# Queries' second products by heads on ACT, the own weighings between the last maxima, one mask matmul per bank

## The chip, the cores and the metric

One core of a Trainium2 chip runs the kernel. The time is that of one execution on the device, in microseconds (us). The kernel before took 374.38 us as the median of three runs (374.15 to 376.06).

PE is the matrix engine (PEld its weight loads), DVE the vector engine, ACT the scalar engine, POOL GpSimd, and SP the engine that issues the DMAs. Each works through its own instructions in order, and they wait for each other by semaphores.

## What is computed

An image batch of 8 x 16 x 16 x 32 passes through three pairs of blocks with residual sums. The change lies in the second one, an attention between the 16 channels' images of a batch, whose keys and queries are made in the frequency domain:

```python
k = fno_layer(tokens_norm, key_w, key_skip_w, key_skip_b, (Hs, Ws))
q = fno_layer(tokens_norm, query_w, query_skip_w, query_skip_b, (Hs, Ws))
v = fno_layer(tokens_norm, value_w, value_skip_w, value_skip_b, (H, W))
scale = jnp.sqrt(jnp.asarray(kf.shape[-1], jnp.float32)) * TEMPERATURE
dprod = jax.nn.softmax(jnp.einsum('bhtd,bhsd->bhts', qf, kf) / scale, axis=-1)
attn = jnp.einsum('bhts,bhsd->bhtd', dprod, vf)
attn = fno_layer(attn, proj_w, proj_skip_w, proj_skip_b, (H, W))
```

There are 16 heads. Behind it come two "mixers" (products with whole 512 x 512 matrices and norms), a linear attention, a convolution with 16 spectral filters (STU), a third attention and a mixture of experts.

## The kernel before

Everything stays on the chip; 128 partitions hold 8 batches x 16 tokens. PSUM is one tensor `ps` of eight banks of 512 columns. What matters here runs from about 50 to 120 us of the span.

**Products.** The spectrum of the tokens lies in `xkq`, three parts of 128 x 128. For keys and queries each part is multiplied by a weight per partition and head, which makes three tables of 128 x 2048: `k1, k2, k3` and `q1, q2, q3`. DVE makes `k1`, `k2`, `q1` and `q2` (`products`, L1508, one instruction a table); ACT makes `k3` and `q3` (`third_products`, L717, one instruction a head, 16 a table). PE turns them into keys and queries: for each of four groups of four heads three products with `kq_inv` (L1017), first the four groups of keys into banks 4 to 7, then the queries into banks 0 to 3. It waits for DVE's tables by `prod_dve`, for ACT's by `prod_act`. ACT copies the groups out: keys (L729), then queries (L732). ACT's order is: `k3`, copies of the spectra onto heads (L725), `q3`, keys, queries.

**Weighing.** The value and projection weights are applied to the spectra `xheads` before the softmax is known. DVE does it in units of two batches: for units 0 to 3 "other" products (L1525, L1526), "own" products (L1529) and a sum (L1533); for units 4 to 7 first the other products, then four own products in place (L1529). Each finished unit counts `weighed` up.

**Scores.** For each of 16 heads PE first writes the mask of the batches into a 128 x 128 piece of a bank (`mask1`, in fp32r, L1028), then adds the product of queries and keys (fp32, two passes, L1029). After four heads a bank is done (`s1_ps`). Into the same banks, 4 to 7, the keys came before.

**Softmax and weighted sum.** DVE works out a small bias (`dc_bias`, L1553 and L1554), takes the maxima over the columns of each bank (L1559, four times), a maximum over heads' tokens (L1561) and subtracts it (L1562); ACT takes the exponential (L735); DVE sums, inverts and multiplies (L1564 to L1566); PE transposes the result (L1050); DVE places it in `pT` (L1571); PE makes the weighted sum (L1060, 24 products of two passes). The second of its two waits is for all eight `weighed`. ACT copies the sum to `mT` (L744), PE transposes it (L1070), and the way back to the image follows (L1076). `dc_bias` is used once, in the copy of these transposes (L1576).

**What runs in between.** PE makes the chosen STU matrices (L1035) behind the scores. POOL clears `mdiag` (L583), which lies over the keys and queries, once all eight units are weighed and all four banks of scores are done; then it makes `phis` (L587 to L589). ACT copies the chosen matrices onto the diagonal blocks of `mdiag` (L741, four copies), before `mT` in its order. The first STU kernels on PE (L1044) need `mdiag` and `phis` and stand between the weighted sum and the transposes of `mT`. SP loads the first mixer's matrix (four DMAs) when all units are weighed, the second one's when the weighted sum is done (L460); the mixers' products are L1089.

**Fillers.** `keep_clock(bank, times, wide)` (L881) issues matmuls whose results nobody reads, where PE would otherwise have nothing to do: 512 columns wide by default, each two passes.

Of the kernel before, what the change touches and what calls it, by code (L numbers as in the profile page):

```python
# [6 lines left out]
P = 128  # L7
B, TT, HH, C = 8, 16, 16, 32
N = TT * HH
# [3 lines left out]
HEADS1 = 16  # L13
# [220 lines left out]
ALU = mybir.AluOpType  # L234
ACT = mybir.ActivationFunctionType
AX_X = mybir.AxisListType.X
# [33 lines left out]
def build(nc, dram, widths, out):  # L270
    ctx = ExitStack()
    with ctx:
# [8 lines left out]
        def sem(name):  # L281
            if name not in sems:
                sems[name] = ctx.enter_context(nc.semaphore(name))
            return sems[name]
# [6 lines left out]
        ps = ctx.enter_context(nc.psum_tensor("ps", [P, 8, 512], F32))  # L291
        pack, col = {}, {}
# [55 lines left out]
        xkq = sb("xkq", P, 3, P)  # L348
        tile2 = lambda a, *n: arena2[:, a:a + int(np.prod(n))]
        by_head = lambda t: t.rearrange("p (h n) -> p h n", h=HEADS1)  # L350
        ksb, qsb, k2, q2 = (by_head(tile2(n * HEADS1 * P, HEADS1 * P)) for n in range(4))

        k1, k3, q1, q3 = (by_head(tile(n * HEADS1 * P, HEADS1 * P)) for n in range(4))
# [18 lines left out]
        wq1, wq2 = sb("wq1", P, HEADS1), sb("wq2", P, HEADS1)  # L372
# [7 lines left out]
        dc_tmp, dc_bias = sb("dc_tmp", P, HEADS1), sb("dc_bias", P, 2)  # L380
# [15 lines left out]
        mask1 = sb22("mask1", P, 2, P)  # L396
# [237 lines left out]
        def _(act):  # L634
# [64 lines left out]
            for kind in range(4):  # L699
                act.wait_ge(sem("w_ps"), kind + 1)  # L700
                for half in range(2):
                    ins = nc.scalar.copy((w_own, w_other)[kind // 2][half][:, kind % 2 * NPAIR:(kind % 2 + 1) * NPAIR],
                                         ps[:, KIND_BANKS[kind], half * NPAIR:(half + 1) * NPAIR])
# [11 lines left out]
            def third_products(dst, w, heads):  # L715
                for h in heads:
                    nc.scalar.activation(dst[:, h, :], xkq[:, 2, :], ACT.Copy, scale=w[:, h:h + 1]).then_inc(sem("prod_act"), 1)  # L717
# [5 lines left out]
            for b in range(B):  # L723
                act.wait_ge(sem("xheads_ps"), b + 1)
                nc.scalar.copy(xheads[:, b].rearrange("p r f -> p (r f)"), ps[:, SPECTRA_BANKS[b], :]).then_inc(sem("xheads"), 1)  # L725
            third_products(q3, wq2, range(HEADS1))
            for g in range(4):
                act.wait_ge(sem("k_ps"), g + 1)
                nc.scalar.copy(ksb[:, 4 * g:4 * g + 4, :].rearrange("p h n -> p (h n)"), ps[:, 4 + g, :]).then_inc(sem("k_ready"), 1)  # L729
            for g in range(4):  # L730
                act.wait_ge(sem("q_ps"), g + 1)
                nc.scalar.activation(qsb[:, 4 * g:4 * g + 4, :].rearrange("p h n -> p (h n)"), ps[:, g, :], ACT.Copy,  # L732
                                     scale=float(QH * QW) ** -0.5).then_inc(sem("q_ready"), 1)
# [19 lines left out]
            for steps in STU_STEPS[0:3]:  # L753
# [11 lines left out]
                                 scale=col["key_sign"]).then_inc(sem("g3_high"), 1)  # L765
# [21 lines left out]
            for g in (1, 3):  # L787
# [3 lines left out]
                                     scale=col["first_out"]).then_inc(sem("zT_act"), 1)  # L791
# [63 lines left out]
        def _(pe):  # L855
            mm, tp = nc.tensor.matmul, nc.tensor.transpose
# [21 lines left out]
            def keep_clock(bank, times, wide=4 * P):  # L878

                for _ in range(times):  # L880
                    mm(ps[:, bank, 0:wide], ident, inv[:, 0, 0:wide], start=True, stop=True)  # L881
# [52 lines left out]
            for a in range(2):  # L934
# [5 lines left out]
                for k in range(2):  # L940
                    for q in range(4):
                        b = 4 * a + q
                        ins = mm(ps[32 * q:32 * q + 32, a, 0:N], hx[:, 2 * b + k, :], alpha[:, b, k, :],
                                 start=(k == 0), stop=(k == 1), tile_position=(0, 32 * q))
# [65 lines left out]
            for n, (bank, first, second, third, name) in enumerate(((4, k1, k2, k3, "k_ps"), (0, q1, q2, q3, "q_ps"))):  # L1010
                pe.wait_ge(sem("xheads"), 4 * n + 4)
                pe.wait_ge(sem("prod_dve"), n + 1)
                for g in range(4):
                    for m, product in ((0, first), (0, second), (1, third)):
                        if m:
                            pe.wait_ge(sem("prod_act"), n * HEADS1 + 4 * g + 4)
                        ins = mm(ps[:, bank + g, :], kq_inv[:, m, :], product[:, 4 * g:4 * g + 4, :].rearrange("p h n -> p (h n)"),  # L1017
                                 start=(product is first), stop=(m == 1))
                    ins.then_inc(sem(name), 1)
            for g in range(4):  # L1020
                pe.wait_ge(sem("k_ready"), g + 1)
                pe.wait_ge(sem("q_ready"), g + 1)

                if g == 0:
                    pe.wait_ge(sem("uT_high"), 2)
                for h in range(4 * g, 4 * g + 4):
                    at = ps[:, 4 + g, (h % 4) * P:(h % 4 + 1) * P]
                    mm(at, mask1[:, 0, :], mask1[:, 1, :], start=True, stop=False)  # L1028
                    ins = mm(at, qsb[:, h, :], ksb[:, h, :], start=False, stop=True)  # L1029
                ins.then_inc(sem("s1_ps"), 1)  # L1030

            pe.wait_ge(sem("mphi_in"), 16)
# [11 lines left out]
                        ins = mm(ps[:, 4 + i % 4, (e % 2) * N:(e % 2 + 1) * N], mdiag[:, e, :], phis[:, :], start=True, stop=True)  # L1044
                    ins.then_inc(sem("hker_ps"), 1)

            keep_clock(3, 4)
            pe.wait_ge(sem("prob_ready"), 1)
            for half in range(2):
                ins = tp(ps[:, 4, half * P:(half + 1) * P], pc[:, 8 * half:8 * half + 8, :].rearrange("p h t -> p (h t)"), ident)  # L1050
# [310 lines left out]
        def _(dve):  # L1361
# [3 lines left out]
            def link(ins):  # L1365
                chain[0] += 1
                ins.then_inc(sem("dve_chain"), 1)
                dve.wait_ge(sem("dve_chain"), chain[0])
# [138 lines left out]
            def products(n, w, dst):  # L1507
                return V.tensor_tensor(dst[:, :, :], xkq[:, n, :].unsqueeze(1).to_broadcast([P, HEADS1, P]),  # L1508
                                       w.unsqueeze(2).to_broadcast([P, HEADS1, P]), ALU.mult)
# [2 lines left out]
            products(1, col["key6"][:, HEADS1:2 * HEADS1], k2).then_inc(sem("prod_dve"), 1)  # L1512
            dve.wait_ge(sem("xtok_high"), 1)
            V.tensor_tensor(xtok[:, 1], ps[:, 2, :], xtok[:, 0], ALU.subtract).then_inc(sem("xtok"), 1)
            products(0, wq1[:, :], q1)
            products(1, col["query6"][:, HEADS1:2 * HEADS1], q2).then_inc(sem("prod_dve"), 1)

            dve.wait_ge(sem("w_ready"), 4)
            over_two = lambda w: w.unsqueeze(1).to_broadcast([P, 2, w.shape[1]])
# [25 lines left out]
            dve.wait_ge(sem("weighed"), 4)  # L1545
            for n in range(5, B):
                other_product(n, turned[n - 4]).then_inc(sem("turned_products"), 1)
            for n in range(4, B):
                dve.wait_ge(sem("turned_products"), n - 3)
                own_product(n, two(n)).then_inc(sem("weighed"), 1)  # L1550

            dve.wait_ge(sem("u_ready"), 1)
            link(V.tensor_reduce(dc_bias[:, 0:1], dc_tmp[:, :], AX_X, ALU.add))  # L1553
            link(V.tensor_scalar(dc_bias[:, 1:2], dc_bias[:, 0:1], col["proj_skip_b"], col["dc_row"], ALU.add, ALU.mult))  # L1554
            for g in range(4):

                r = slice(4 * g, 4 * g + 4)
                dve.wait_ge(sem("s1_ps"), g + 1)
                link(V.tensor_reduce(pc[:, r, :], ps[:, 4 + g, :].rearrange("p (h b t) -> p h t b", h=4, t=TT), AX_X, ALU.max))  # L1559
            over_t = lambda t: t[:, :].unsqueeze(2).to_broadcast([P, HEADS1, TT])  # L1560
            link(V.tensor_reduce(negmax1[:, :], pc[:, :, :], AX_X, ALU.max, negate=True))  # L1561
            V.tensor_tensor(pc[:, :, :], pc[:, :, :], over_t(negmax1), ALU.add).then_inc(sem("s1_less_max"), 1)  # L1562
            dve.wait_ge(sem("prob_exp"), 1)
            link(V.tensor_reduce(rowsum1[:, :], pc[:, :, :], AX_X, ALU.add))  # L1564
            link(V.reciprocal(recip1[:, :], rowsum1[:, :]))
# [3 lines left out]
            for odd in range(2):  # L1569

                ins = V.tensor_copy(pT[:, :, odd, :].rearrange("p a (q u t) -> p a q u t", u=2, t=TT)[:, :, :, odd, :],  # L1571
                                    ps[:, 4, 0:2 * P].rearrange("p (a q u t) -> p a q u t", a=2, u=2, t=TT)[:, :, :, odd, :])
            ins.then_inc(sem("probT"), 1)
            dve.wait_ge(sem("specT_ps"), 1)
            V.tensor_copy(spec[:, 1, :], ps[:, 2, P:2 * P])
            V.tensor_scalar(spec[:, 0, :], ps[:, 2, 0:P], dc_bias[:, 1:2], None, ALU.add).then_inc(sem("specT_dve"), 1)  # L1576
# [262 lines left out]
```

## Time and profile before

| | |
|---|---|
| median of three runs | 374.38 us |
| the profiled execution | 373.70 us |
| its span, first to last instruction | 371.9 us |
| mean granted clock of PE | 0.978 |
| PE busy | 337.8 us (91%) |
| DVE busy | 255.1 us (69%) |
| ACT busy | 177.2 us (48%) |
| POOL busy | 92.1 us (25%) |

The span lies 1.8 us under the time of its execution; the rest is before the first and after the last instruction. A busy PE can be a PE that works on fillers, and the share of an engine is a mean over stages with different limits, so the stage from 50 to 120 us has to be read for itself: first the chain of waits (what ended last, followed back), then the time line of each engine (start, duration, line, operation, output and input, count, and in brackets the idle time before it with what ended it). The granted clock is told as a share of full speed: 1.00 and 0.50 are the two levels, what lies between is a mean over a stretch.

### The profile page before, as it was taken

To read this page: it belongs to the slowest core of one execution; us is meant where nothing else is said; L and a number is where in the kernel's file an instruction comes from. 1 tells how busy PE (TensorE), PEld (TensorE's weight loads), DVE (VectorE), ACT (ScalarE), POOL (GpSimd) and SP (SyncE) were. 2 spreads that over 40 slices of the span, in tenths; PEclk is the share of its full clock that TensorE was granted. 3 is DMA by queue.
4 is the path that set the end of the run, shared out by engine and by line. 5 is a ranking of instruction groups with operands and counts; after the bars stand their busy time and mean duration, and the time that the engine had idled before them with its cause. 6 is when DMAs were issued, how large, how long until landed. Compare 5 with 4: busy or idle time off the path is not lost.

```text
span 371.9 us, 7403 instructions
## 1 busy us (share of the span) xinstructions
PE 337.8 (91%) x2993; PEld 195.9 (53%) x2993; DVE 255.1 (69%) x511; ACT 177.2 (48%) x368; POOL 92.1 (25%) x166
## 2 busy tenths in 40 slices
PE   4969789999999999899999999999999999998880
PEld 2454255456465666357955555555555555554370
DVE  4785759998154486400065789999989899864967
ACT  2576269522464531000023467766776776664240
POOL 3876069705120100000000001121112112125206
PEclk9988999999999999999989999999999999999996
DMA  7900010001220000000000000000000000000000
GB/s 246 415 2 3 0 31 2 0 0 46 83 96 1 2 4 3 0 0 2 0 2 2 0 3 2 2 3 2 2 2 3 2 3 2 2 1 2 0 2 29
DMA packets 5046, 9.27 MB, mean 25 GB/s; under 512 B 2322, under 2 KB 2962, under 8 KB 4626
## 3 DMA queue, kind: packets, MB, share of 16 engines
q1 hardware_dynamic: 5012, 8.79, 6.7%
q8 instruction: 24, 0.39, 0.4%
q14 instruction: 10, 0.08, 0.1%
HBM read 8.51 MB, written 0.54 MB: 24 GB/s over the span
## 4 chain that ended last, share of the span: by engine, by line
PE 63%; DVE 25%; POOL 4%; ACT 2%; issue 2%; DMA 1%; SPq 0%; DVEq 0%; POOLq 0%; ACTq 0%
PE ps L1202 17%; PE ps L1223 9%; PE ps L1175 8%; PE ps L881 4%; PE ps L1214 3%; PE ps L1208 2%; DVE arena L1508 2%; PE ps L1044 2%; PE ps L1089 2%; PE ps L1196 2%; POOL arena L629 2%; PE ps L1060 1%; DVE wT L1451 1%; DVE negm L1690 1%; PE ps L1234 1%
## 5 line engine op out<-in xcount | busy, mean ns | idle before, releaser
L1690 DVE TENSOR_REDUCE negm<-ps 128x2 f32<-128x512 f32 x128 | 85.4, 675 | 15.7 <-PE ps L1202 14.5
L806 ACT ACTIVATE probT<-ps 128x512 f32<-128x512 f32 x128 | 69.5, 594 | 40.7 <-PE ps L1208 40.7
L1208 PE MATMUL ps<-zmax,wq 32*128 32x256 f32 x512 | 75.8, 400 | 0.0
L1202 PE MATMUL ps<-wq,zr 32*128 32x256 f32 x512 | 73.3, 400 | 0.0
L1202 PEld LDWEIGHTS ps<-wq,zr 32*128 32x128 f32 x512 | 46.3, 184 | 27.2 <-DVE negm L1690 14.3
L613 POOL TENSOR_TENSOR o<-raw,recipT 128x256 f32<-128x256 f32 x32 | 23.5, 734 | 119.0 <-DVE recipT L1712 98.4
L1208 PEld LDWEIGHTS ps<-zmax,wq 32*128 32x128 f32 x512 | 47.9, 184 | 2.2 <-issue 1.2
L881 PE MATMUL ps<-inv,pack_c 128*128 128x512 f32 (+2 forms) x100 | 45.3, 573 | 0.9 <-DVE stat L1420 0.9
L1223 PE MATMUL ps<-probT,zp 128*32 128x256 f32 x512 | 40.5, 389 | 0.8 <-ACT raw L812 0.8
L1175 PE MATMUL ps<-u,arena 128*128 128x512 f32 (+42 forms) x128 | 29.9, 395 | 0.3 <-DVE u L1668 0.3
L881 PEld LDWEIGHTS ps<-inv,pack_c 128*128 128x128 f32 x100 | 17.8, 197 | 16.9 <-issue 14.8
L1175 PEld LDWEIGHTS ps<-u,arena 128*128 128x128 f32 x128 | 20.9, 190 | 10.0 <-issue 5.5
L1671 DVE TENSOR_TENSOR sq<-ps,span 128x512 f32<-128x512 f32 x1 | 0.7, 690 | 31.6 <-PE ps L874 31.6
L1017 PE MATMUL ps<-arena,kq_inv 128*128 128x512 f32 x48 | 20.8, 594 | 0.3 <-issue 0.3
L750 ACT COPY arena<-ps 128x512 f32<-128x512 f32 x16 | 14.9, 1081 | 12.3 <-PE ps L1044 12.3
L1223 PEld LDWEIGHTS ps<-probT,zp 128*32 128x32 f32 x512 | 11.0, 108 | 13.5 <-issue 9.3
L607 POOL MEMSET zp<- 128x16 f32 x1 | 0.1, 127 | 68.3 <-ACT zp L822 68.3
L1700 DVE STREAM_TRANSPOSE sumsT<-raw 128x256 f32<-128x256 f32 x32 | 13.9, 435 | 4.5 <-ACT raw L812 4.5
L783 ACT COPY c<-ps 128x512 f32<-128x512 f32 x1 | 0.6, 586 | 33.5 <-PE ps L1175 33.5
L645 ACT ACTIVATE root<-stat 128x16 f32<-128x16 f32 (+1 forms) x6 | 1.3, 220 | 29.4 <-DVE stat L1420 17.5
L1017 PEld LDWEIGHTS ps<-arena,kq_inv 128*128 128x128 f32 x48 | 9.0, 190 | 11.7 <-issue 11.3
L1044 PE MATMUL ps<-phis,arena 128*128 128x256 f32 x64 | 14.7, 381 | 0.0
(335 smaller groups left out, 576.1 us busy)
## 6 DMA issues: line engine op xcount, KB each, us to landing
pack_p<-in_p SPq DMA_DIRECT2D x1, 1372.5 KB, 10.7
fwd<-in_fwd SPq DMA_DIRECT2D x1, 1024.0 KB, 8.6
inv<-in_inv SPq DMA_DIRECT2D x1, 1024.0 KB, 13.1
x<-mix_shifted SPq DMA_DIRECT2D x4, 256.0 KB
fwd<-mix_shifted SPq DMA_DIRECT2D x4, 256.0 KB
kq_fwd<-in_kq_fwd SPq DMA_DIRECT2D x1, 768.0 KB, 6.5
mphi<-in_mphi SPq DMA_DIRECT2D x1, 512.0 KB, 11.2
pack_c<-in_c SPq DMA_DIRECT2D x1, 351.5 KB, 4.7
```

The costliest lines, as they stand in the source:

```text
L613: tt(o3[:, q % 8, :], raw3[:, q % 4, :], recipT[:, q % 2, :], ALU.mult).then_inc(sem("o3"), 1)
L750: nc.scalar.copy(hker[:, :, :].rearrange("p l e -> p e l")[:, 2 * i:2 * i + 2, :], ps[:, 4 + i % 4, :].rearrange("p (e l) -> p e l", e=2)) ...
L806: nc.scalar.activation(probT3[:, h % 8, :], ps[:, 3 + h % 3, :], ACT.Exp, scale=float(C) ** -0.5).then_inc(sem("exp3"), 1)
L881: mm(ps[:, bank, 0:wide], ident, inv[:, 0, 0:wide], start=True, stop=True)
L1017: ins = mm(ps[:, bank + g, :], kq_inv[:, m, :], product[:, 4 * g:4 * g + 4, :].rearrange("p h n -> p (h n)"), start=(product is first), st ...
L1044: ins = mm(ps[:, 4 + i % 4, (e % 2) * N:(e % 2 + 1) * N], mdiag[:, e, :], phis[:, :], start=True, stop=True)
L1175: ins = mm(ps[:, 2, :].rearrange("p (b n) -> p b n", b=B)[:, :, m:nb], hker[:, 4 * m:4 * m + 4, :].rearrange("p l e -> p (l e)"), u4[:, :, ...
L1202: return mm(ps[:, score_bank(h), t * N:(t + 1) * N], zr[r, q // 4 * N + t * P:q // 4 * N + (t + 1) * P], wq[r, q % 8, :], start=True, stop ...
L1208: return mm(ps[:, 3 + h % 3, c * N:(c + 1) * N], wq[r, q % 8, c * P:(c + 1) * P], zmax3[r, q % 2, :], start=True, stop=True, tile_position ...
L1223: ins = mm(ps[32 * j:32 * j + 32, 7, 0:N], zp[:, q // 4 * 2 + c, :], probT3[:, (4 * q + j) % 8, c * N:(c + 1) * N], start=(c == 0), stop=( ...
L1690: V.tensor_reduce(negm[:, h // 4 % 2, :, 32 * (h % 4)], ps[:, score_bank(h), :].rearrange("p (t n) -> p t n", t=2), AX_X, ALU.max, negate= ...
L1700: V.transpose(sumsT[:, :], raw3[:, q % 4, :]).then_inc(sem("sumsT"), 1)
```

## The change

ACT makes `q2` with 16 instructions, one a head, behind `q3` and ahead of the copies of the keys. PE waits for it group by group by a new semaphore, `q2_ready`. DVE makes `q1` alone and goes on to the weighing. Of the last four own products DVE does units 4 and 5 ahead of the maxima, unit 6 between the first and the second maximum, and unit 7 behind the subtraction, while ACT takes the exponential. `dc_bias` moves behind the placing of `pT`. PE writes the mask of a whole bank with one matmul of 512 columns, whose moving operand repeats the 128 columns four times. Of the fillers ahead of the transposes four become two, and one of half the width is added.

```diff
             third_products(q3, wq2, range(HEADS1))
+            for h in range(HEADS1):
+                nc.scalar.activation(q2[:, h, :], xkq[:, 1, :], ACT.Copy,
+                                     scale=col["query6"][:, HEADS1 + h:HEADS1 + h + 1]).then_inc(sem("q2_ready"), 1)
             for g in range(4):
                 act.wait_ge(sem("k_ps"), g + 1)
...
                         if m:
                             pe.wait_ge(sem("prod_act"), n * HEADS1 + 4 * g + 4)
+                        elif product is q2:
+                            pe.wait_ge(sem("q2_ready"), 4 * g + 4)
...
+                mm(ps[:, 4 + g, :].rearrange("p (h n) -> p h n", h=4), mask1[:, 0, :], mask1[:, 1:2, :].to_broadcast([P, 4, P]),
+                   start=True, stop=False)
                 for h in range(4 * g, 4 * g + 4):
                     at = ps[:, 4 + g, (h % 4) * P:(h % 4 + 1) * P]
-                    mm(at, mask1[:, 0, :], mask1[:, 1, :], start=True, stop=False)
-                    ins = mm(at, qsb[:, h, :], ksb[:, h, :], start=False, stop=True)
+                    ins = mm(at, qsb[:, h, :], ksb[:, h, :], start=False, stop=(h % 4 == 3))
                 ins.then_inc(sem("s1_ps"), 1)
...
-            keep_clock(3, 4)
+            keep_clock(3, 2)
+            keep_clock(3, 1, N)
             pe.wait_ge(sem("prob_ready"), 1)
...
-            products(0, wq1[:, :], q1)
-            products(1, col["query6"][:, HEADS1:2 * HEADS1], q2).then_inc(sem("prod_dve"), 1)
+            products(0, wq1[:, :], q1).then_inc(sem("prod_dve"), 1)
...
-            for n in range(4, B):
+            def own_straight(n):
                 dve.wait_ge(sem("turned_products"), n - 3)
                 own_product(n, two(n)).then_inc(sem("weighed"), 1)
 
-            dve.wait_ge(sem("u_ready"), 1)
-            link(V.tensor_reduce(dc_bias[:, 0:1], dc_tmp[:, :], AX_X, ALU.add))
-            link(V.tensor_scalar(dc_bias[:, 1:2], dc_bias[:, 0:1], col["proj_skip_b"], col["dc_row"], ALU.add, ALU.mult))
+            own_straight(4)
+            own_straight(5)
             for g in range(4):
                 r = slice(4 * g, 4 * g + 4)
+                if g == 1:
+                    own_straight(6)
                 dve.wait_ge(sem("s1_ps"), g + 1)
                 link(V.tensor_reduce(pc[:, r, :], ps[:, 4 + g, :].rearrange("p (h b t) -> p h t b", h=4, t=TT), AX_X, ALU.max))
             over_t = lambda t: t[:, :].unsqueeze(2).to_broadcast([P, HEADS1, TT])
             link(V.tensor_reduce(negmax1[:, :], pc[:, :, :], AX_X, ALU.max, negate=True))
             V.tensor_tensor(pc[:, :, :], pc[:, :, :], over_t(negmax1), ALU.add).then_inc(sem("s1_less_max"), 1)
+            own_straight(7)
             dve.wait_ge(sem("prob_exp"), 1)
...
             ins.then_inc(sem("probT"), 1)
+            dve.wait_ge(sem("u_ready"), 1)
+            link(V.tensor_reduce(dc_bias[:, 0:1], dc_tmp[:, :], AX_X, ALU.add))
+            link(V.tensor_scalar(dc_bias[:, 1:2], dc_bias[:, 0:1], col["proj_skip_b"], col["dc_row"], ALU.add, ALU.mult))
             dve.wait_ge(sem("specT_ps"), 1)
```

## Rows read from the trace of the kernel before

**Rows 1.** Chain of waits, 84-122 us: start us, us, engine, tile, line.
```profile
93.45 5.36 PE ps L1060 x48
98.81 1.06 PE ps L1044 x4
...
111.15 3.70 PE ps L1089 x8
...
120.68 1.54 PE ps L1089 x3
```

**Rows 2.** DVE's time line: start us, duration us, engine, line, operation.
```profile
60.20 2.28 DVE L1508 TENSOR_TENSOR arena<-xkq,pack_p 128x2048 f32<-128x2048 f32 x1
62.40 0.68 DVE L1525 TENSOR_TENSOR kq_fwd<-mdiag,x 128x512 f32<-128x512 f32 x1
```

**Rows 3.** DVE's time line, 80.5 to 93.5 us, same columns.
```profile
81.61 4.62 DVE L1529 TENSOR_TENSOR mdiag<-mdiag,x 128x1024 f32<-128x1024 f32 x4
86.16 0.16 DVE L1553 TENSOR_REDUCE dc_bias<-dc_tmp 128x1 f32<-128x16 f32 x1
...
86.66 2.87 DVE L1559 TENSOR_REDUCE pc<-ps 128x64 f32<-128x512 f32 x4
...
90.01 0.42 DVE L1562 TENSOR_TENSOR pc<-pc,negmax 128x256 f32<-128x256 f32 x1
90.92 0.42 DVE L1564 TENSOR_REDUCE rowsum<-pc 128x16 f32<-128x256 f32 x1 [0.48 <-ACT pc L735]
...
91.67 0.65 DVE L1566 TENSOR_TENSOR pc<-pc,recip 128x256 f32<-128x256 f32 x1
```

**Rows 4.** PE's weight loads, one head of the scores: time line, same columns.
```profile
82.38 0.19 PEld L1028 LDWEIGHTS ps<-mask 128*128 128x128 f32 x1
82.49 0.30 PEld L1029 LDWEIGHTS ps<-arena 128*128 128x128 f32 x2
82.72 0.19 PEld L1028 LDWEIGHTS ps<-mask 128*128 128x128 f32 x1
```

**Rows 5.** PE's weight loads of nine 512-wide fp32r matmuls, before the products.
```profile
58.12 1.92 PEld L997 LDWEIGHTS ps<-wT 128*128 128x128 f32 x9 [0.69 <-DVE wT L1514]
```

**Rows 6.** PE's time line, 84.9 to 93.6 us; xN counts passes.
```profile
86.57 0.44 PE L1029 MATMUL ps<-arena 128*128 128x128 f32 x2
86.85 1.88 PE L1035 MATMUL ps<-mphi,choose 128*128 128x512 f32 x4
88.56 3.60 PE L881 MATMUL ps<-inv,pack_c 128*128 128x512 f32 x8
92.37 0.44 PE L1050 MATMUL ps<-pack_c,pc 128*128 128x128 f32 x2 [0.21 <-DVE pc L1566]
```

**Rows 7.** ACT's time line, 58 to 100 us; in brackets: idle before.
```profile
62.48 4.81 ACT L717 ACTIVATE arena<-xkq,wq 128x128 f32<-128x128 f32 x16
...
81.69 0.60 ACT L732 ACTIVATE arena<-ps 128x512 f32<-128x512 f32 x1 [1.98 <-PE ps L1017]
...
90.80 4.07 ACT L741 COPY arena<-ps 32x1024 f32<-32x1024 f32 x4
98.88 0.59 ACT L744 COPY mT<-ps 128x512 f32<-128x512 f32 x1 [4.01 <-PE ps L1060]
```

**Rows 8.** POOL's time line, 58 to 112 us.
```profile
87.16 3.51 POOL L583 MEMSET arena<- 128x4096 f32 x1 [14.79 <-PE ps L1029]
...
92.13 0.99 POOL L589 TENSOR_SCALAR phis<-phis,pick 128x256 f32<-128x256 f32 x1
```

**Rows 9.** Stretches: us, PE busy (instructions), granted clock, DMA share, GB/s.
```profile
24.00:26.00 2.00, 0.74 (x2) 0.68 0.00 0
26.00:28.00 2.00, 2.00 (x11) 0.50 0.00 0
...
30.00:32.00 2.00, 2.00 (x21) 0.61 0.00 0
```

**Rows 10.** Stretches: us, granted clock, DMA share, GB/s.
```profile
112.00:116.00 4.00, 1.00 0.00 0
```

## The prediction

> **What bounds the kernel now.** I read the list of engines first, then the chain of waits around the change, then the time lines of DVE, PE, ACT and POOL in that stretch, and last the granted clock and the DMA share. PE is the busiest engine overall, but the question is which engine ends last in this stage. DVE works through product tables, weighing, maxima and softmax with hardly a wait [rows 2, 3], and the chain is on it. Only at 93.45 does the chain pass to PE, for the 48 passes of the weighted sum, and it stays there through most of the stages behind [rows 1]. PE's 24 products L1017 and the scores L1028/L1029 run beside DVE; the scores end at 87.01 (86.57 + 0.44) [rows 6], when DVE has only begun the maxima (86.66) [rows 3]. ACT is free from 82.29 to the softmax and again for 4.01 us before it copies mT at 98.88 [rows 7]. So a microsecond taken off DVE between 60 and 92 us is worth up to a microsecond, until PE's scores or the work behind POOL's memset is late instead.
>
> **Part 1, the queries' second table goes to ACT.** DVE's L1508 for q2 starts at 60.20 and the next instruction at 62.40 [rows 2]: DVE gains 2.20 us, and the weighing starts that much sooner. On ACT the same form, q3 by heads, took 4.81 us for 16, 0.30 each [rows 7]. So q2 runs from 67.29 (62.48 + 4.81) to 72.1. Behind it in ACT's queue are the four copies of the keys (0.60 each, as L732), now done at 74.5, and the first query copies. The last query copy waits 1.98 us for PE and starts at 81.69 [rows 7]; the scores don't start before that either. A group of three products takes PE 2.58 us (the 1.98 + 0.60 between two copies), so PE wants the last four heads of q2 at about 79.9, and they are there at 72.1. With the keys' four copies and three of the queries' behind it, ACT would be through at 72.1 + 7 x 0.60 = 76.3, so I cost the move to ACT at nothing: 5.4 us of waiting cover it. Without that cover the 4.8 us would come in whole.
> The same rows put the table at 4.8 us on ACT against 2.2 on DVE. Where ACT set the pace, the part would cost 2.6 us (374.38 + 2.6 = 377.0) instead of bringing 1.85; with ACT waiting as in rows 7 it brings something. The Trainium skill ("ScalarE: Activation LUTs", Rules for kernel authors) says to do multiplications on VectorE and not on ScalarE, which speaks against this part and for the first of the two; that is rival 3.
>
> **Part 2, a wide mask matmul per bank.** A score head costs 0.34 us of PE now (82.38 to 82.72), of which the narrow mask takes 0.11 and the two passes of the product 0.23 [rows 4]. A 512-wide matmul in the same type took 0.22 ((1.92 - 0.19) / 8) [rows 5]. A bank goes from 4 x 0.34 = 1.36 to 0.22 + 4 x 0.23 = 1.14. PE's start of the scores doesn't move. Bank 0 ends now 12 heads (4.08) before 87.01, at 82.93, and then at 82.71; the last at 87.01 - 4 x 0.22 = 86.13. Whoever waits gets going 0.15 later (POOL's memset at 87.16 after 87.01) [rows 6, 8]: 82.86 and 86.28. Nearest price on the other side: the wide mask costs four narrow ones (0.44) and nothing is gained. I take 0.22, since type and width are those of rows 5.
>
> **Part 3, DVE's new order.** The four own products take 1.14 each (81.61 to 86.16) and the dc bias 0.50 behind them (86.16 to 86.66) [rows 3]. Now 4 and 5 run from 81.61 - 2.20 = 79.41 to about 81.75. Then DVE waits for bank 0, 1.1 us, to 82.86: half of the 2.20 is lost again in a new wait. Maxima take 0.72 each (2.87 / 4): bank 0 to 83.58, product 6 to 84.72, bank 1 to 85.44, bank 2 to 86.16; bank 3 is ready at 86.28, so to 87.00. As now, the subtraction starts 0.48 behind the maxima (89.53 to 90.01) [rows 3], at 87.48. Product 7 follows at 87.90 and ends at 89.05. The exponential would let DVE go on 0.91 after the subtraction's start (90.01 to 90.92), at 88.39, so product 7 hides it and adds 0.66. The sums start at 89.07, the multiply 0.75 later (90.92 to 91.67) [rows 3], at 89.82. It takes 0.65 as now, or 0.42 like the subtraction, the same shape; I keep 0.65. The transposes start at 90.52 instead of 92.37 [rows 6]: **1.85 us sooner**. The dc bias is needed after the weighted sum and hides in DVE's wait for it.
>
> **Part 4, the fillers.** PE's eight filler passes took 3.60 us [rows 6]; four of them and the two half as wide take 2.14. PE now reaches them at 85.97 + 1.71 (the two choice matmuls, 86.85 to 88.56) = 87.68 and is through at 89.9, 0.6 before the transposes. They delay nothing.
>
> **What is late next.** POOL's memset waits for all eight weighings and for the scores. Now the scores are last, at 87.16 [rows 8]. After the change product 7 is, at 89.05: the memset runs from 89.20 to 92.71. Behind it ACT copies the four diagonal blocks, 0.13 later and for 4.07 us [rows 7, 8]: done at 96.91 instead of 94.87. The phi products on POOL end 2.45 behind the memset (93.12 against 90.67) [rows 8], at 95.16, and cover themselves. The first STU kernels on PE wait for those blocks, and so does ACT's copy of mT, behind them in its queue. The weighted sum ends at 98.81 - 1.85 = 96.96 [rows 1]. So the blocks, with 4 us of slack now, come up level: whatever DVE might gain beyond 1.85 (0.23 with the short multiply) is lost on this path. The gain at 98.81 is 1.85, bounded by 1.0 (rival 1) and 2.1.
> SP's eight loads of the mixers wait too. The first four are issued when product 7 is done, at about 89.1 instead of 86.2. All eight now need until about 112, when the DMA share falls to nothing [rows 10], 25.8 us for both sets; if that were all transfer time, the sets would be there by 102.0 and 114.9, wanted at 111.15 - 1.85 = 109.3 and 120.68 - 1.85 = 118.8 [rows 1]. Hidden; without that cover each microsecond of lateness costs one.
> Behind 98.81 the stages hang on each other and move as a block. **Sum:** 373.70 of the profiled execution - 1.85 = 371.85. That execution ran 0.68 under the median of 374.38, so against the median I forecast **372.5**, within 372.1 to 373.0.
>
> **Rivals.**
> 1. The wide mask saves nothing (0.44 instead of 0.22). Then the last bank is ready at 87.16 as now, 0.88 later than in the sum, and the whole tail with it: gain 1.0, **373.4**. For it: broadcast operands of this kind aren't in the trace; against: rows 5.
> 2. The clock falls where fillers went, and the kernel is **slower**. The granted clock was 0.68 of full in 24 to 26 us, 0.50 in the two slices between and 0.61 in 30 to 32 [rows 9]: 1.28 + 4.00 + 1.56 = 6.8 us at the lower level (1.2 of 2.4 GHz), after PE had been busy 0.74 of 2 us. Falling like that at 92 us, with PE on the chain to 111, it would take 3.4 us: **375.9**. It decides from a fall of 3.7 us on. Against it: the gap before the transposes grows only from 0.2 to 0.6 us, and PE's work around it is dense.
> The Trainium skill ("TensorE: Matmul & The Clock Gate", Why this matters for your kernels) warns of idle gaps between bursts of matmuls because the clock falls back in them, which speaks for this rival.
> 3. ACT is late with q2 and sets the pace: **377.0** with no cover left, as worked out in part 1. The seven copies must be through at 81.69, so 67.29 + 16p + 7 x 0.60 = 81.69 says from where it decides: p = 0.64 us a head, against 0.30 in rows 7.
>
> **How the numbers follow.** The forecast 0.65; rival 1 0.13; rival 2 0.09; rival 3 0.02; 0.11 for more gain, if neither the wait for bank 0 nor the blocks bind: DVE's own saving is 2.20 + 0.50 + 0.48 (its wait for the exponential [rows 3]) = 3.2, which gives 371.2. A difference under 0.5% (1.87 us) is about what a measurement of this kernel can't tell from no change. The forecast lies on that bound, so I split it: faster 0.42 (0.31 of the forecast and the 0.11); slower 0.05 (rival 3, and a second fall on top of rival 2, which alone stays 0.4% over); same 0.53. The range runs from 371.0 (the larger gain) to 374.2 (rival 1, or a fall half as long as rival 2's).
>
> **What would show it.** Right: DVE's first weighing at about 60.2; a wait of about 1 us before the first maximum; scores ending near 86.1; transposes near 90.5; the memset near 89.2, the block copies ending near 96.9 and the first STU matmuls starting with them. Wrong: a query copy that starts late on ACT, scores still ending at 87.0, a clock under 1.00 between 86 and 112, or STU matmuls that wait for the blocks well past the weighted sum.

## The result and the profile after

The changed kernel takes **373.29 us** (median of 14 runs, 372.61 to 374.18); the kernel before took 374.97 beside it (14 runs, 374.07 to 376.06). The ratio is 0.9956 (95% interval 0.9942 to 0.9970), a gain of 1.68 us or 0.44%. The forecast was a gain of 1.85, to 372.5 within 372.1 to 373.0; 373.29 lies above that band and inside the wider range of 371.0 to 374.2.

The profiled execution of after took 374.10 us with a span of 372.3, which is 0.4 more than the span before, although the stage of the change became shorter. So the stage has to be measured inside the trace: from the start of DVE's first key table (52.95 before, 54.90 after) to the first STU matmul on PE (on PE's time line 98.74 before, where the chain [rows 1] counts it from 98.81, the end of the pass ahead, and 98.81 after). It took 98.74 - 52.95 = 45.79 us before and 98.81 - 54.90 = **43.91** after, 1.88 less. Everything in after's trace stands 54.90 - 52.95 = 1.95 later than before's clock for a reason that lies ahead of the stage; the numbers of after below are given as they stand, and in brackets less 1.95, on the clock of the prediction.

The busy times on the page of after show the move: DVE's fell from 255.1 us, ACT's rose from 177.2:

```profile
PE 339.6 (91%) x2979; PEld 197.5 (53%) x2979; DVE 253.2 (68%) x510; ACT 181.7 (49%) x384; POOL 93.7 (25%) x166
```

DVE's time line of after (start us, duration us, engine, line, operation, output and input, count, idle time before it and what ended it), beside [rows 2, 3]:

```profile
54.90 2.29 DVE L1515 TENSOR_TENSOR arena<-xkq,wk 128x2048 f32<-128x2048 f32 x1
...
59.91 2.28 DVE L1515 TENSOR_TENSOR arena<-xkq,wq 128x2048 f32<-128x2048 f32 x1
62.11 0.68 DVE L1531 TENSOR_TENSOR kq_fwd<-mdiag,x 128x512 f32<-128x512 f32 x1
...
81.44 2.35 DVE L1535 TENSOR_TENSOR mdiag<-mdiag,x 128x1024 f32<-128x1024 f32 x2
84.74 0.69 DVE L1567 TENSOR_REDUCE pc<-ps 128x64 f32<-128x512 f32 x1 [0.95 <-PE ps L1035]
85.47 1.23 DVE L1535 TENSOR_TENSOR mdiag<-mdiag,x 128x1024 f32<-128x1024 f32 x1
86.61 1.41 DVE L1567 TENSOR_REDUCE pc<-ps 128x64 f32<-128x512 f32 x2
88.18 0.69 DVE L1567 TENSOR_REDUCE pc<-ps 128x64 f32<-128x512 f32 x1 [0.16 <-PE ps L1035]
...
89.36 0.42 DVE L1570 TENSOR_TENSOR pc<-pc,negmax 128x256 f32<-128x256 f32 x1
89.70 1.22 DVE L1535 TENSOR_TENSOR mdiag<-mdiag,x 128x1024 f32<-128x1024 f32 x1
...
91.57 0.43 DVE L1575 TENSOR_TENSOR pc<-pc,recip 128x256 f32<-128x256 f32 x1
```

The first weighing starts at 62.11 (60.16, in place of 62.40 before), the four own products at 81.44 (79.49) instead of 81.61. Then DVE waits 0.95 for bank 0 of the scores. The subtraction starts at 89.36 (87.41), the multiply at 91.57 (89.62) and it takes 0.43, not 0.65.

PE's time line of after (PEld: weight loads), beside [rows 4, 6]:

```profile
83.42 1.09 PEld L1035 LDWEIGHTS ps<-arena 128*128 128x128 f32 x8 [0.24 <-issue]
84.43 0.19 PEld L1031 LDWEIGHTS ps<-mask 128*128 128x128 f32 x1
84.54 1.09 PEld L1035 LDWEIGHTS ps<-arena 128*128 128x128 f32 x8
85.55 0.19 PEld L1031 LDWEIGHTS ps<-mask 128*128 128x128 f32 x1
...
89.63 2.31 PE L884 MATMUL ps<-inv,pack_c 128*128 128x512 f32 x6
92.06 0.44 PE L1057 MATMUL ps<-pack_c,pc 128*128 128x128 f32 x2
...
98.81 1.10 PE L1050 MATMUL ps<-phis,arena 128*128 128x256 f32 x4 [0.31 <-ACT arena L744]
```

From mask to mask a bank takes 85.55 - 84.43 = 1.12 us. The transposes start at 92.06 (90.11), and the first STU matmuls wait 0.31 for ACT's block copies.

ACT's and POOL's time lines of after, beside [rows 7, 8]:

```profile
69.09 4.80 ACT L728 ACTIVATE arena<-xkq,pack_p 128x128 f32<-128x128 f32 x16
73.77 2.03 ACT L732 COPY arena<-ps 128x512 f32<-128x512 f32 x4
...
83.61 0.60 ACT L735 ACTIVATE arena<-ps 128x512 f32<-128x512 f32 x1 [1.98 <-PE ps L1022]
...
94.58 4.09 ACT L744 COPY arena<-ps 32x1024 f32<-32x1024 f32 x4 [4.34 <-POOL arena L583]
98.69 0.59 ACT L747 COPY mT<-ps 128x512 f32<-128x512 f32 x1
```

```profile
91.03 3.51 POOL L583 MEMSET arena<- 128x4096 f32 x1 [15.26 <-DVE mdiag L1535]
```

The 16 products of q2 take 4.80, and ACT still waits 1.98 for PE before the last query copy, as in [rows 7]. The memset now waits for DVE's product 7 (`mdiag L1535`), no longer for PE's scores, and ACT goes from the blocks straight to mT, where it had 4.01 us to spare. After's chain (start us, us, what) shows the new order: product 7, the memset, four block copies, STU, and further on the first mixer.

```profile
89.36 0.42 DVE pc L1570
89.78 1.15 DVE mdiag L1535
...
91.03 3.52 POOL arena L583
...
94.58 1.00 ACT arena L744
...
97.66 1.01 ACT arena L744
...
98.81 1.10 PE ps L1050 x4
...
111.26 3.70 PE ps L1096 x8
```

### The profile page after: what moved, and what is told of

It is laid out like the page before. It is cut to its first block, busy times and chain, and to the rows that moved or that the text cites. A ratio compares the mean times of both kernels' runs of the same rounds, so it can differ in the third digit from the quotient of the medians.

```text
span 372.3 us, 7390 instructions
## 1 busy us (share of the span) xinstructions
PE 339.6 (91%) x2979; PEld 197.5 (53%) x2979; DVE 253.2 (68%) x510; ACT 181.7 (49%) x384; POOL 93.7 (25%) x166
## 4 chain that ended last, share of the span: by engine, by line
PE 70%; DVE 20%; ACT 4%; POOL 3%; issue 2%; DMA 1%; DVEq 0%; POOLq 0%; ACTq 0%
PE ps L1209 17%; PE ps L1230 9%; PE ps L1182 8%; PE ps L1022 6%; PE ps L1221 3%; PE ps L884 2%; PE ps L1215 2%; PE ps L1050 2%; PE ps L1096 2%; PE ps L1203 2%; PE ps L864 2%; POOL arena L629 2%; DVE wT L1458 1%; DVE negm L1702 1%; PE ps L1241 1%
## 5 line engine op out<-in xcount | busy, mean ns | idle before, releaser
L884 PE MATMUL ps<-inv,pack_c 128*128 128x512 f32 (+2 forms) x98 | 43.6, 564 | 0.9 <-DVE stat L1427 0.9
```

## The experiments

The theory: the gain is what the sum made of it (a new wait for the scores, then product 7, then the memset and the blocks), and each part is worth what its rows say. The rivals: the new order of DVE brings the gain or takes from it; the fillers or the masks bring nothing; the gain is given back behind the stage. "Stage" is the stretch defined above (45.79 before, 43.91 after), "rest" the span less the end of the stage, and "at equal clock" is explained with the last runs. Ratios are to the kernel before as timed in the same series, where its medians were 374.53 (q2_on_dve, pool_scores_only and the two own_first kernels), 374.57 (narrow_masks, old_fillers and the two q2 kernels) and 374.49 (after_again, best_again), so the 374.97 of the first row belongs to after alone.

| kernel | stage | against before | rest | median, runs | ratio to before (95%) | at equal clock |
|---|---|---|---|---|---|---|
| before | 45.79 | | 273.2 | 374.97, 14 | | |
| after | 43.91 | -1.88 | 273.5 | 373.29, 14 | 0.9956 (0.9942 to 0.9970) | -1.91 |
| q2_on_dve | 44.87 | -0.92 | 273.9 | 375.08, 10 | 1.0005 (0.9989 to 1.0021) | -0.44 |
| narrow_masks | 44.78 | -1.01 | 274.1 | 374.03, 10 | 0.9985 (0.9964 to 1.0005) | -0.68 |
| old_fillers | 44.50 | -1.29 | 274.2 | 374.41, 10 | 0.9981 (0.9959 to 1.0003) | -0.94 |
| q2_alone | 45.34 | -0.45 | 273.3 | 374.40, 10 | 0.9992 (0.9973 to 1.0011) | -0.04 |
| q2_and_fillers | 44.09 | -1.70 | 273.1 | 373.68, 10 | 0.9961 (0.9947 to 0.9975) | -1.59 |
| pool_scores_only | 43.53 | -2.26 | 273.7 | 373.19, 10 | 0.9960 (0.9947 to 0.9974) | -2.29 |
| own_first | 43.22 | -2.57 | 273.4 | 372.13, 5 | 0.9939 (0.9917 to 0.9962) | -2.46 |
| own_first_less_fill | 42.97 | -2.82 | 273.6 | 372.86, 6 | 0.9945 (0.9927 to 0.9963) | -2.47 |
| before_again | 45.79 | 0.00 | 273.2 | 374.04, 1 | | |
| after_again | 43.90 | -1.89 | 273.3 | 373.06, 5 | 0.9961 (0.9948 to 0.9973) | -1.91 |
| best_again | 42.99 | -2.80 | 273.3 | 372.27, 5 | 0.9942 (0.9929 to 0.9956) | -2.47 |
| before_third | 45.78 | -0.01 | 273.2 | 374.48, 1 | | |

### One part of the change undone

**q2_on_dve**: q2 back on DVE.

```diff
-            for h in range(HEADS1):
-                nc.scalar.activation(q2[:, h, :], xkq[:, 1, :], ACT.Copy,
-                                     scale=col["query6"][:, HEADS1 + h:HEADS1 + h + 1]).then_inc(sem("q2_ready"), 1)
...
-            products(0, wq1[:, :], q1).then_inc(sem("prod_dve"), 1)
+            products(0, wq1[:, :], q1)
+            products(1, col["query6"][:, HEADS1:2 * HEADS1], q2).then_inc(sem("prod_dve"), 1)
```

> The changed kernel with the queries' second table made on DVE again, everything else as changed. Theory 1: DVE comes 2.20 us later to the weighing, but 1.1 of it was spent waiting for the first bank; the last maximum starts 1.1 us later: stage 45.0, time 1.1 us over the changed kernel. Rival (the table is worth its whole 2.20 us): stage 46.1, slower than the kernel before. Rival (the order of the products and the masks bring the gain, not the table): 43.9.

Stage 44.87: within the change the move of q2 is worth 44.87 - 43.91 = 0.96, not the 2.20 by which DVE gains. The other 1.24 is lost where the prediction put it, in waits for the scores: 0.95 for bank 0 and 0.16 for the last bank in after, none in this run. The medians differ by more (375.08 against 373.29) than the 1.1 expected; the last section of the experiments comes back to that.

**narrow_masks**: one mask matmul a head, as before.

```diff
-                mm(ps[:, 4 + g, :].rearrange("p (h n) -> p h n", h=4), mask1[:, 0, :], mask1[:, 1:2, :].to_broadcast([P, 4, P]),
-                   start=True, stop=False)
...
-                    ins = mm(at, qsb[:, h, :], ksb[:, h, :], start=False, stop=(h % 4 == 3))
+                    mm(at, mask1[:, 0, :], mask1[:, 1, :], start=True, stop=False)
+                    ins = mm(at, qsb[:, h, :], ksb[:, h, :], start=False, stop=True)
```

> The changed kernel with one narrow mask matmul a head again (16 instead of 4). Stage as before: start of the first key table on DVE to the first STU matmul on PE, 45.79 us before, 43.91 in the changed kernel. Theory 1 (the last score bank sets when the maxima end): the last bank is ready 0.88 us later and everything behind it too: stage 44.8. Rival (DVE's own work sets the pace, the masks are hidden): 43.9 to 44.0.

Stage 44.78, 0.87 longer. DVE's last maximum waits 0.65 for PE (time line, DVE):

```profile
88.76 0.69 DVE L1566 TENSOR_REDUCE pc<-ps 128x64 f32<-128x512 f32 x1 [0.65 <-PE ps L1034]
```

Rival 1 priced a mask that saves nothing at 0.88. PE's scores were the bound as soon as DVE was early, so the masks count in full.

**old_fillers**: eight filler passes ahead of the transposes, as before.

```diff
-            keep_clock(3, 2)
-            keep_clock(3, 1, N)
+            keep_clock(3, 4)
```

> The changed kernel with the four 512-wide fillers of the kernel before (3.42 us instead of 2.14 ahead of the transposes). Theory 1: PE comes out of them 1.0 us after the softmax is ready, the transposes are that much later, 0.31 of it is covered by the wait for the blocks: stage 44.6. Rival (fillers are idle time and cost nothing): 43.9. Rival (they keep the clock up): the granted clock is 1.00 from 86 to 112 us in both, so this one gives 43.9 as well.

Stage 44.50, 0.59 longer. PE's time line shows no idle time ahead of the transposes, while DVE had finished the multiply at 90.46 + 0.42 = 90.88:

```profile
88.52 3.60 PE L884 MATMUL ps<-inv,pack_c 128*128 128x512 f32 x8
91.95 0.38 PE L1056 MATMUL ps<-pack_c,pc 128*128 128x128 f32 x2
```

### One part alone, and two

**q2_alone**: before, with q2 on ACT and nothing else.

```diff
+            for h in range(HEADS1):
+                nc.scalar.activation(q2[:, h, :], xkq[:, 1, :], ACT.Copy,
+                                     scale=col["query6"][:, HEADS1 + h:HEADS1 + h + 1]).then_inc(sem("q2_ready"), 1)
...
+                        elif product is q2:
+                            pe.wait_ge(sem("q2_ready"), 4 * g + 4)
...
-            products(0, wq1[:, :], q1)
-            products(1, col["query6"][:, HEADS1:2 * HEADS1], q2).then_inc(sem("prod_dve"), 1)
+            products(0, wq1[:, :], q1).then_inc(sem("prod_dve"), 1)
```

> The kernel before with one part of the change alone: ACT makes the queries' second table, DVE does not. Order of DVE, narrow masks, fillers and dc_bias as before. Theory 1: DVE comes 2.20 us sooner to the maxima, three of them run ahead, the last waits for the last bank (87.16 on the clock of the kernel before, so 1.65 sooner than now), the softmax is ready at 90.5 instead of 92.37, but the fillers end at 91.98: stage 45.4, so 0.4 us of gain only. Rival (the table is worth 2.20): 43.6.

Stage 45.34: of 2.20 us only 0.45 arrive. DVE's last maximum waits for PE's scores, and DVE's copies to pT wait 2.11 for the transposes:

```profile
87.56 0.69 DVE L1563 TENSOR_REDUCE pc<-ps 128x64 f32<-128x512 f32 x1 [0.51 <-PE ps L1034]
...
92.92 0.49 DVE L1575 COPY pT<-ps 128x128 f32<-128x128 f32 x2 [2.11 <-PE ps L1055]
```

The chain of this kernel names the fillers as the reason; work that nobody reads sets the end:

```profile
89.17 3.43 PE ps L884 x8
92.60 0.23 PE ps L1055 x2
```

**q2_and_fillers**: the same, with the six passes.

```diff
-            keep_clock(3, 4)
+            keep_clock(3, 2)
+            keep_clock(3, 1, N)
```

> The kernel before with two parts of the change: the queries' second table on ACT and the shorter fillers; DVE's order, the narrow masks and dc_bias as before. Theory 1: the fillers end at 90.7, level with the softmax, POOL's memset keeps its start at the scores' end: stage 44.1, nearly all of the gain of the whole change (43.91) without the new order and the wide masks. Rival (the new order is what makes the table's move pay): 45.0 or more.

Stage 44.09, 1.25 less than q2_alone. Narrow masks and the old order of DVE kept, this has 1.70 of the whole change's 1.88.

### DVE's order and POOL's wait

**own_first**: all four own products ahead of the maxima, the rest as in after.

```diff
             own_straight(5)
+            own_straight(6)
+            own_straight(7)
             for g in range(4):
-                if g == 1:
-                    own_straight(6)
...
-            own_straight(7)
```

> The changed kernel with the four last own products ahead of the maxima, fillers as in the changed kernel. Theory 1: the softmax would be ready 0.57 us sooner, but the fillers end at 89.82 on the clock of the kernel before and hold the transposes, so 0.29 of it comes through, and the 0.31 us of PE's wait for the blocks goes too; stage 43.3 (43.91 in the changed kernel). Theory 2 (order helps): 44.4 to 45.0.

Stage 43.22, 0.69 *less* than after. From q2_and_fillers to here it is 44.09 - 43.22 = 0.87, again the price of the masks: the bias, too, stands elsewhere in the two, but the last maximum waits for its bank in both (0.52 and 0.15). No run has the wide masks with the bias in its old place; as the bias takes 0.50 and only 0.15 of wait is left here, some 0.35 would be lost that way (an estimate from these rows). So the new places of units 6 and 7 cost time, while the later place of the bias does not.

**own_first_less_fill**: the same with four filler passes ahead of the transposes, two of them half as wide.

```diff
-            keep_clock(3, 2)
+            keep_clock(3, 1)
             keep_clock(3, 1, N)
```

> The changed kernel, but all four last own products stand ahead of the first maximum again (dc_bias stays late), and one 512-wide filler less. I measure the stage from the start of the first key table on DVE to the first STU matmul on PE: 45.79 us before, 43.91 in the changed kernel. Theory 1 (after the change PE's last score bank sets when the maxima end, and product 7, put behind the subtraction, is on the path twice: 0.57 us ahead of the sums, and ahead of POOL's memset, whose blocks then hold up the STU matmuls by 0.31): products 6 and 7 fit into DVE's wait for the banks, the maxima end as before, the memset starts with the scores' end; stage 43.0, time 0.9 us under the changed kernel, ratio to the kernel before 0.993. Theory 2 (DVE's sheer work still sets the pace, the order brings the gain by hiding product 7 behind the exponential): stage 44.4 to 45.0, slower than the changed kernel.

Stage 42.97, the shortest. The times don't show the 0.25 against own_first: the median is higher (372.86 against 372.13), and the intervals overlap. DVE's time line: the wait for bank 0 is gone, and the exponential is waited for again (0.48):

```profile
81.50 4.63 DVE L1535 TENSOR_TENSOR mdiag<-mdiag,x 128x1024 f32<-128x1024 f32 x4
86.04 2.14 DVE L1567 TENSOR_REDUCE pc<-ps 128x64 f32<-128x512 f32 x3
88.34 0.69 DVE L1567 TENSOR_REDUCE pc<-ps 128x64 f32<-128x512 f32 x1 [0.16 <-PE ps L1035]
...
90.43 0.42 DVE L1572 TENSOR_REDUCE rowsum<-pc 128x16 f32<-128x256 f32 x1 [0.48 <-ACT pc L738]
```

Counted from the first key table POOL's memset starts at 88.38 - 55.06 = 33.32, in after at 91.03 - 54.90 = 36.13, and ACT's copy of mT waits for PE again, not for the blocks (time lines of POOL and ACT):

```profile
88.38 3.51 POOL L583 MEMSET arena<- 128x4096 f32 x1 [16.13 <-PE ps L1035]
```

```profile
98.16 0.58 ACT L747 COPY mT<-ps 128x512 f32<-128x512 f32 x1 [2.15 <-PE ps L1067]
```

Both orders wait 0.16 for the last bank, so what DVE does ahead of it costs nothing here; product 7 behind the subtraction lies on the path. The transposes start at 91.65 - 55.06 = 36.59 here and at 92.06 - 54.90 = 37.16 in after: product 7 adds 0.57 there.

**pool_scores_only**: after, with POOL's memset waiting for the scores alone.

```diff
-            pool.wait_ge(sem("weighed"), B)
```

> The changed kernel, but POOL's memset waits for the four score banks alone and not for the eight weighings; the cleared area is that of keys and queries, which the weighing doesn't touch. Theory 1: the memset starts at the scores' end, some 2.8 us sooner, the blocks are copied before the weighted sum ends, and PE's 0.31 us of wait ahead of the STU matmuls goes: stage 43.6 instead of 43.91, no more, since product 7 stays ahead of the sums. Rival: memset and product 7 get in each other's way (both write SBUF), product 7 takes up to 2 us longer, stage 44 to 46. Rival: the blocks were the only bound, stage 42.5 or less.

Stage 43.53, 0.38 less than after. POOL starts at 87.75, and the STU matmuls no longer wait:

```profile
87.75 3.51 POOL L582 MEMSET arena<- 128x4096 f32 x1 [16.10 <-PE ps L1034]
```

So 0.38 of the 0.69 that the new order costs goes through the memset's wait. Of the other 0.31, product 7 on DVE accounts for 0.26: the transposes come at 91.61 - 54.45 = 37.16 here and in own_first, where the fillers hold them, at 92.04 - 55.14 = 36.90. The last 0.05 is lost between the transposes and the STU matmuls.

### Where the timed gain falls short of the stage

The medians gain 0.2 to 1.2 us less than the stage (1.68 against 1.88 in after), q2_on_dve's 1.5 less. Four more runs, all of kernels as they were: **after_again**, **best_again** (own_first_less_fill) and **before_again** in one series on one chip, **before_third** on another.

> The changed kernel once more. Theory 1: stage 43.9 again wherever it starts; timed against the kernel before 0.9950 (1.88 us of 374.6), inside the interval of the first timing. Rival (part of the stage's gain is given back behind 99 us): 0.9960 or more, and the stretch from the first STU matmul to the end longer than in the kernel before by as much.

> The kernel of own_first_less_fill once more, on the same chip as the changed kernel. Theory 1: stage 43.0, time 0.9 us under the changed kernel, 0.9925 of the kernel before. Rival (the gain of the new order in the stage is lost behind it): the same time as the changed kernel.

> The kernel before once more, for a second profile. The stage from the first key table on DVE to the first STU matmul on PE took 45.79 us in its first profile, and the key table began at 52.95; in nine profiles of kernels that are the same up to there it began between 53.42 and 55.17. Theory 1 (the start moves from execution to execution with the clock between 24 and 36 us, the stage does not): stage 45.8 again, start later than 52.95. Rival (the change itself delays what stands ahead of the stage): start at 52.9 to 53.0 again.

> The kernel before a third time, for one more start of the first key table: 52.95 and 53.27 in its two profiles, 53.42 to 55.17 in eleven of kernels whose code is the same up to there. Theory 1 (chance: the granted clock of the first 36 us differs from execution to execution): a start anywhere from 52.9 to 55.2. Rival (the altered kernels start their stage later as a rule, by about 0.4 us or more, which would be what their times lack against their stages): below 53.5 again. The stage itself 45.8 by both.

The stages repeat within 0.02. after_again's ratio is the 0.9961 of its rival (0.9960 or more), but the stretch behind the stage isn't longer by as much (273.3 against 273.2). best_again was 0.79 faster than after_again, where 0.9 was expected; their intervals overlap a little. What doesn't repeat is where the stage starts: 52.95, 53.27 and 53.72 in three profiles of before, 54.90 and 53.84 in two of after. The same kernel moves by 1.06, so a shift of this kind needs no change of code. An effect of the change on it isn't ruled out, though: the three starts of before are among the four earliest of the 14 profiles, and 53.72 lies only just above the 53.5 up to which the rival went. The stretches (us, PE busy and instructions, granted clock, DMA share, GB/s) show what the start goes with. Before, then before_third, then after:

```profile
20.00:36.00 16.00, 12.40 (x79) 0.79 0.01 2
124.00:144.00 20.00, 18.67 (x416) 1.00 0.01 3
184.00:200.00 16.00, 15.32 (x173) 0.89 0.00 1
```

```profile
20.00:36.00 16.00, 13.28 (x75) 0.68 0.01 2
23.00:26.00 3.00, 2.68 (x12) 0.50 0.00 0
```

```profile
20.00:36.00 16.00, 12.93 (x70) 0.68 0.01 2
23.00:26.00 3.00, 1.80 (x10) 0.71 0.00 0
184.00:200.00 16.00, 14.99 (x170) 0.89 0.01 2
```

Between 20 and 36 us PE ran at the lower level for 16 x (1 - 0.79) x 2 = 6.7 us in one and for 16 x 0.32 x 2 = 10.2 us in the others. Of the 14 profiles three have the shorter stretch (before, before_again, q2_alone), and their stages start earliest, at 52.95 to 53.42. The other eleven have 0.68; there the stage starts between 53.72 and 55.17, the later the later the clock fell (0.50 from 23 to 26 us in before_third, which starts at 53.72; 0.71 in after, 54.90). The three variants with the longest rest (q2_on_dve, narrow_masks, old_fillers) have a fall at another place, between 124 and 144 us, and none at 184 to 200, as here in q2_on_dve:

```profile
124.00:144.00 20.00, 19.26 (x408) 0.91 0.01 2
184.00:200.00 16.00, 13.91 (x183) 1.00 0.00 1
```

That is 20 x 0.09 x 2 = 3.6 us at the lower level in a stretch that all other profiles cross at 1.00, and a rest of 273.9 to 274.2 instead of 273.1 to 273.7. The fall at 184 to 200 us in before is as long (16 x 0.11 x 2 = 3.5 us), so the longer rest goes with the place of the fall and not with a longer one. Whether these variants' code moves it isn't shown, with one profile of each. So part of the shortfall goes with the granted clock. A straight line through the 162 executions whose mean clock is listed, with one level for each kernel and one slope, gives 0.16 us for each 0.001 of clock; the levels are the last column of the table. They lie within 0.5 of the stage's gains, after's at -1.91 against -1.88. After's 19 executions ran at 0.9727 in the mean and before's 67 at 0.9759, which at that slope gives 0.5 us back. This is a reading of the records and not a test, and the mean clock is a rough measure: it also counts the last microseconds, where PE has no work left. Why it was never as high in after's 19 executions as in 23 of before's 67 (0.978 and more), though PE's program ahead of 36 us is the same, stays open, and with it whether the change itself costs this 0.5 us.

## Why the prediction held and where it didn't, point by point

**DVE 2.20 sooner** held (60.16 for 60.2), **half of it lost in a wait for bank 0**: forecast 1.1, measured 0.95. Undone, q2 is worth 0.96. **ACT's move at nothing** held: 4.80 us, with the 1.98 before the last query copy left. The Trainium skill ("ScalarE: Activation LUTs", Rules for kernel authors) prefers VectorE for a multiplication. On price the rows agree (4.80 against 2.28 a table); rival 3, which followed from it, fell, as ACT's time was free.

**The wide mask at 1.14 a bank** measured 1.12, and rival 1 fell. **Last bank ready at 86.28**: the last maximum starts at 88.18 (86.23). **Product 7 adds 0.66**: 0.57 against own_first_less_fill. **Fillers through at 89.9** (its terms 87.68 + 2.14 give 89.82), **0.6 ahead of the transposes, delaying nothing**: in own_first and q2_and_fillers, where the fillers hold the transposes, these start 2.15 behind the fillers' start (92.04 - 89.89, 92.01 - 89.86), so in after PE was through at 89.63 + 2.15 = 91.78 (89.83). The transposes start at 90.11, so 0.28 was left, and two wide passes more cost 0.59 of stage (old_fillers).

**The multiply, kept at 0.65**, was mis-sized: 0.43. With it, and with sums that started a little earlier, the transposes came at 90.11 and not at 90.52. Those 0.4 us didn't reach the end. "Whatever DVE might gain beyond 1.85 is lost on this path" held: the blocks ended at 98.67 (96.72, forecast 96.91), PE waited 0.31 for them, and STU started at 96.86 in place of 96.89 as forecast (98.74 - 1.85). pool_scores_only is the test: with that wait gone, 0.38 came through.

**The mixers' loads, hidden**: issued at 91.01 and 98.56 (89.06 and 96.61), and the first mixer's products start at 111.26 (109.31, wanted at 109.3).

**"373.70 of the profiled execution - 1.85"** is the weak step: it took one execution's time ahead of the stage as fixed, and it was one with a high clock (0.978). After's profile started its stage 1.95 later and had a longer span than before's. The base of the 372.5 was a median of three runs, 374.38; fourteen gave 374.97, and most of the 0.79 by which 372.5 missed is that 0.59. By the time alone rival 1 (373.4) lies nearer to 373.29 than the forecast does; what decides against it is the trace, with 1.12 us a bank and 1.88 less in the stage. **"Behind 98.81 the stages hang on each other and move as a block"** held for after (rest 273.5 and 273.3 against 273.2) but not for three of the variants, by up to 1 us.

**Rival 2** didn't happen where it was put: the clock was 1.00 from 60 to 180 us in after. Falls elsewhere go with the differences of the start and the rest.

```profile
60.00:180.00 120.00, 115.23 (x781) 1.00 0.05 19
```
The **more gain** case (3.2 us, 371.2) was open, though not in this change: own_first_less_fill has 2.82 of it in the stage, of which 1.67 and 2.22 arrived in the two timings. The prediction priced product 7 behind the subtraction and didn't weigh it against leaving it where it was, though its own numbers allowed that: four products from 79.41 end at 83.96, three maxima at 86.12, before the last bank at 86.28.

## What to carry to other kernels

When an engine on the chain is relieved, work out first which producer is late next (here PE's last bank), then put work into the wait that opens ahead of it (products 6 and 7 cost nothing there) and not behind it (product 7 added 0.57 us); and check that fillers shrink with the gap they fill. A wait that is broader than its reader needs (the memset's for all weighings) is harmless until its last event moves onto the chain. Where the gain is smaller than the spread of the start of a stage, compare stage lengths inside traces, with the granted clock of each execution beside them.

## What the runs showed of the hardware

The multiply of 128 x 256 on DVE takes 0.65 us in all three profiles of before, where it meets POOL's `phis` product L588, which reads SBUF (91.40 to 92.03 before, multiply 91.67), and 0.42 to 0.43 in after and the variants, where it meets the memset. The Trainium skill ("SBUF — State Buffer", Who interferes with whom) says that a DVE instruction with two SBUF inputs contends with a GpSimd instruction that reads SBUF and not with one that only writes; the trace agrees, though no run changes POOL's instruction alone. The second half shows again in product 7: it took 1.22 beside the memset in pool_scores_only and 1.22 ahead of it in after, and the memset 3.51 in both.

The granted clock's falls came at four places of the span (20 to 36, 124 to 144, 180 to 200 us and behind 356), and which of them occurred, and for how long, differed between executions of one kernel: at 184 to 200 us it was 0.89 in after and 1.00 in after_again.
